# Graph attention with residual and layer norm on eight cores: the tile of the dense rows moves from second to fourth place

### What is the reference?

```python
def _L0_gnn_ref(h, adj, W):
    Wh = h @ W.T
    norms = jnp.linalg.norm(Wh, axis=1, keepdims=True)
    sim = Wh @ Wh.T / (norms * norms.T + EPS)
    mask = (adj > 0) | jnp.eye(N, dtype=bool)
    alpha = jax.nn.softmax(jnp.where(mask, sim, -jnp.inf), axis=1)
    return alpha @ Wh

return _layernorm(x + _L0_gnn_ref(x, adj, L0_gnn_W), axis=-1)
```

### What was edited?

The heavy tile is tile 4 instead of tile 2. The tables by tile (rounds, kept neighbours, blocks) and the order of the rows follow; tile 2 becomes an ordinary tile. The second part of the hub's products, which VectorE makes between the steps of `neighbours(2)`, stands at point 4 there instead of 6: an ordinary tile has points 0 to 4 only.

```diff
-HEAVY = 2
+HEAVY = 4
 HEAVY_ROWS = 78
 HUB_CAP = 5
-ROUNDS = [0, 1, 2, 1, 1, 1, 1, 1, 1]
+ROUNDS = [0] + [1 + (t == HEAVY) for t in range(1, TILES)]
 ONES = [6, 3, 3, 3, 3, 3, 3, 3, 3]
-KEEP = [32, 16, 32, 16, 16, 16, 16, 16, 16]
-QUAD_BLOCKS = [None, 1, 2, 1, 1, 1, 1, 1, 1]
+KEEP = [32] + [16 * (1 + (t == HEAVY)) for t in range(1, TILES)]
+QUAD_BLOCKS = [None] + [1 + (t == HEAVY) for t in range(1, TILES)]
...
                     if i == 2 and parts > 0:
                         products(u, 0)
-                    if i == 6 and t == 1:
+                    if i == (6 if HEAVY == 2 else 4) and t == 1:
                         products(u, 1)
...
-    return np.concatenate([others[:P - HUB], np.arange(HUB), heavy, others[P - HUB:]])
+    ahead = P - HUB + P * (HEAVY - 2)
+    return np.concatenate([others[:P - HUB], np.arange(HUB), others[P - HUB:ahead], heavy, others[ahead:]])
```

### What did one profiled run look like?

One profiled execution on the slowest core, in us unless ns is written; L12 is line 12 of the kernel. 1 busy time (PEld: TensorE's weight loads), 2 busy tenths in 40 slices (PEclk: granted clock), 3 DMA queues, 4 the chain that ended last, 5 costly groups with the idle time before them and its releaser, 6 DMA issues.

```text
span 181.5 us, 3618 instructions; the slowest of 8 cores (176.3 to 181.5 us)
## 1 busy us (share of the span) xinstructions
PE 133.8 (74%) x1168; PEld 96.3 (53%) x1168; DVE 114.4 (63%) x513; ACT 109.2 (60%) x167; POOL 74.3 (41%) x116
## 2 busy tenths in 40 slices
PE   0059994696999699549998995797897697769300
PEld 0048843355587496229776754564764565547100
DVE  6389630752699925094735968478678668744780
ACT  3214983878297795484798699369967632436100
POOL 2000347202600277807400762770781780773530
PEclk9999997569699957955899697559659659999955
DMA  4994999999997899999987899799799220020102
GB/s 153 253 272 144 341 266 323 292 286 293 259 314 228 298 289 275 331 304 293 282 266 245 253 277 287 227 323 319 256 318 354 70 69 29 24 69 2 58 31 70
DMA packets 9374, 41.01 MB, mean 226 GB/s; under 512 B 1623, under 2 KB 3934, under 8 KB 5766
## 3 DMA queue, kind: packets, MB, share of 16 engines
q1 hardware_dynamic: 7382, 36.40, 62.8%
q0 software_dynamic: 1968, 4.33, 9.8%
HBM read 40.73 MB, written 1.05 MB: 230 GB/s over the span
## 4 chain that ended last, share of the span: by engine, by line
DMA 44%; PE 17%; DVE 16%; ACT 7%; issue 7%; another core or an unknown queue 3%; POOL 3%; DVEq 0%; SPq 0%; POOLq 0%; ACTq 0%
DMA adj_sb<-adj 40%; PE v L1212 7%; ACT mask L931 5%; PE words_ps L1130 3%; PE t L1159 3%; DMA adj_sb<-adj_h 2%; DMA gathered_mem<-x,idx 2%; DVE squares_out L730 1%; POOL gathered_mem L502 1%; DVE cand_all L609 1%; PE st_ps L1188 1%; PE v L1274 1%; DVE words_left L614 1%; DVE z L769 1%
## 5 line engine op out<-in xcount | busy, mean ns | idle before, releaser
L931 ACT ACTIVATE mask<-adj_sb,minus_half 128x2048 bf16<-128x2048 int32 (+2 forms) x33 | 63.6, 1941 | 9.4 <-DMA adj_sb<-adj 6.8
L502 POOL DMA_INDIRECT gathered_mem<-x,idx x41 | 42.3, 1033 | 23.7 <-DVE idx L697 11.0
L1212 PE MATMUL v<-wT_sb,gT 128*128 128x256 f32 x156 | 48.8, 466 | 0.3 <-ACT gT L973 0.3
L1212 PEld LDWEIGHTS v<-wT_sb,gT 128*128 128x128 f32 x156 | 34.5, 233 | 7.7 <-issue 1.8
L609 DVE MAX8 cand_all<-words_ps 128x8 f32<-128x64 f32 x64 | 9.2, 217 | 22.1 <-PE words_ps L1130 13.7
L512 POOL TENSOR_TENSOR n_col<-ss,cf_sb 128x4 f32<-128x4 f32 (+2 forms) x9 | 1.8, 197 | 49.4 <-DVEq L731 45.6
L983 ACT ACTIVATE gathered_mem<-v 128x512 f32<-128x512 f32 (+1 forms) x22 | 11.6, 543 | 17.1 <-PE v L1212 10.7
L1130 PE MATMUL words_ps<-packw,mask 128*128 128x8 bf16 x520 | 16.6, 167 | 7.1 <-ACT mask L931 5.9
L1130 PEld LDWEIGHTS words_ps<-packw,mask 128*128 128x128 bf16 x520 | 15.2, 99 | 9.5 <-ACT mask L931 7.8
L1159 PE MATMUL t<-cf_sb,gathered_mem 128*128 128x128 f32 x82 | 16.1, 336 | 3.8 <-DMA gathered_mem<-x,idx 3.8
L973 ACT ACTIVATE gT<-t 128x512 f32<-128x512 f32 (+1 forms) x21 | 11.8, 580 | 10.8 <-PE t L1159 10.5
(11 more groups left out here) (147 smaller groups left out, 222.0 us busy)
## 6 DMA issues: line engine op xcount, KB each, us to landing
adj_sb<-adj SPq DMA_DIRECT2D x28, 1024.0 KB
adj_sb<-adj SPq DMA_DIRECT2D x4, 896.0 KB
x_sb<-xown SPq DMA_DIRECT2D x2, 512.0 KB, 9.7
out<-z SPq DMA_DIRECT2D x8, 128.0 KB, 1.7
gathered_mem<-x,idx POOLq DMA_INDIRECT x41, 8.0
adj_sb<-adj_h SPq DMA_DIRECT2D x1, 512.0 KB
cf_sb<-cf SPq DMA_DIRECT2D x1, 469.0 KB
w_sb<-w SPq DMA_DIRECT2D x1, 256.0 KB, 6.9
```

The costliest lines, as they stand in the source:

```text
L502: pool.indirect_dma_start(out=x_slot(j), out_offset=None, in_=x, in_offset=bass.IndirectOffsetOnAxis(ap=idx[:, j:j + 1].bitcast(U32), axis=0),
L931: act.activation(to, of, ACT.Sign, bias=minus_half[:, :]).then_inc(converted, 1)
L1212: at = pe.matmul(v_ps[p % 2][:, b * D:(b + 1) * D], gT[:, p % 2, b * D + h * P:b * D + (h + 1) * P], wT_sb[:, h, :], start=(h == 0), stop= ...
```

### What were the times without the change?

| what | value |
|---|---|
| time, median of 3 | 182.84 us (181.19 to 185.01) |
| profiled execution, its own time | 183.26 us |
| its span on the slowest core, core 1 | 181.5 us (cores 176.3 to 181.5) |
| busy on core 1: TensorE, VectorE, ScalarE, GpSimd | 133.8, 114.4, 109.2, 74.3 us |
| share of the chain that ended last: DMA, TensorE, VectorE, ScalarE | 44, 17, 16, 7% |
| mean busy share of the 16 DMA engines, 20 to 43 us | 0.95 |
| the same, 43 to 60, 60 to 80, 80 to 100 us | 0.89, 0.98, 0.88 |
| the same, 100 to 120, 120 to 142, 142 to 182 us | 0.89, 0.92, 0.14 |
| SyncE's queue at the adj loads: waited for earlier adj loads (lines 425, 430, 432) | 78.8, 12.0, 2.6 us in total |
| SyncE's queue at line 432: waited for ScalarE's conversions | 0.4 us in total |

### What was expected?

The prediction took the adj stream to bound the kernel until 142 us, with a 40 us tail behind it. Minus 1.5 us for the stream plus 1 us reaching the tail made nearly nothing: 182.3 us, range 179 to 186.5 us.

### Faster or slower?

The edit cost 5.5% of the run time.

The kernel takes 192.84 us after the change (median of 4 runs, 192.45 to 195.63) against 182.85 us before: 1.055 times as long, with a 95% interval of 1.050 to 1.059. The profiled execution took 192.89 us with a span of 191.1 us. Some executions are slow, with one die at a lower granted clock, so each ratio with an interval is of fast executions alone, while the medians are of all that were timed.

What follows compares the result with a forecast made beforehand.

Steps and rivals of the forecast that it cites:

- the lag that the move brings to the tail: After stage 5, 4 us of heavy projection plus some left from VectorE, less 5.2 us won back: 0 to 2 us reach the tail.
- The adj stream bounds the kernel until 142 us: The adj loads, 16.4 us a tile, set the pace until 142 us; heavy-tile lag counts only at the stream or tail.
- Ordinary stages win back about 2.6 us each: Ordinary stages run at 13.8 us against the stream's 16.4 us; two stages before the tail win back 5.2 us.
- VectorE's extra work is 2.8 us: The heavy tile's second round of maxima adds 2.8 us to VectorE, leaving stage 1 for stage 3.
- The heavy projection costs 4 us: The heavy tile's projection stage costs about 4 us over an ordinary one, moving from stage 3 to stage 5.
- The stream wins 1 to 2 us: Lags of start and heavy tile no longer add up, so the adj stream may win 1 to 2 us.
- The other place of the hub's products: Moving the hub's products to another point moves no work of weight.
- The strongest way to a slower end: Stages 3 to 5 already lag 5 us, the heavy projection adds 4; 9 less 5.2 us reach the tail: 187 us.

### Why was the prediction wrong?

The prediction was 182.3 us, no change, in a range of 179 to 186.5 us; the time is 192.84 us. The step that failed is the lag that the move brings to the tail. It was put at 4 us of the heavy projection and some more of VectorE, of which two ordinary stages would win back 5.2 us. The lag at the end of stage 5 was 10 us (135.7 us against 125.8 us), and 0.6 us was won back.

The main cause is a term the prediction did not have. On one die, TensorE's completions reach the other engines late while GpSimd issues indirect gathers, and those that the stage waits for came only about 1 to 3 us after the run of gathers was over; this wait is called the hold here. The heavy tile has eight gathers in a row, and the change moves that run from stage 2 to stage 4. A stage is the time from one tile's list product on TensorE to the next tile's. Stage 4 grew from 13.5 to 20.3 us on the slowest core, and from 12.7 to 13.9 us on a core of the other die. With four of the eight gathers left out the changed kernel took 1.014 times the time before (0.986 to 1.042) instead of 1.055. With all eight kept but a pause in the middle it took 186.55 us against 183.56 us, and stage 4 took 13.5 to 14.9 us on the die concerned. The kernel before, given four useless gathers in stage 4, went from 183.56 to 188.89 us. These runs were made on other chips than the full change, each beside the kernel before.

Point by point:

- *The adj stream bounds the kernel until 142 us, and a lag counts only if it reaches the stream or the tail.* Too simple. Before, the chain of waits ran through the loads up to 43 us and again from 105 to 142 us, and through the engines between. The stream binds up to some lag only: the slowest core took no stage from 4 on in under 13.2 us, before or after, so at most about 3 us a stage can be won against the stream's 16.4. With four useless gathers added, stage 4 was 4.8 to 6.0 us longer on the die concerned, the three stages behind it were together only 0.1 to 1.2 us shorter, and the time rose by 5.3 us. In the kernel after the DMA fell to a share of 0.16 at 136 us, and the last two conversions waited for no load.
- *Ordinary stages win back about 2.6 us each, so 5.2 us of a late lag are regained.* The 2.6 us were the gap between 13.8 us of an ordinary stage and 16.4 us of the stream for a tile. As a gain against the stream it is right, but the kernel before needed it itself: stage 4 began 7 us behind the stream's pace there (97.6 us against 41.5 + 3 x 16.4 = 90.7 us), and three stages were just enough. Nothing was left for more lag. Stages 6 and 7 together took 26.5 us after and 27.1 us before: against the kernel before, 0.6 us regained instead of 5.2.
- *Why the same hold was cheap before.* In stage 2 completions were held about as long (5.6 to 6.2 us against 6.0 to 7.2 us), but five stages stood behind it. With four of those early gathers left out the kernel before took 182.88 us against 184.43 us (0.993, interval 0.982 to 1.003, so perhaps nothing), though stage 2 became 0.9 to 5.4 us shorter. Later stages took part of it back (on one core two of them were 4.4 us longer), and the other die is near: in those runs its slowest core stood at 179.2 us, that of the die concerned at 180.8 us.
- *VectorE's extra work is 2.8 us.* This term was mis-sized. It counted only the second round of words; with the listing of 32 neighbours the extra is 8 us (13.8 against 5.6 us for an ordinary tile). Before, it ran in stage 1 beside TensorE's start products, which ended at about the same time, so taking it away there won nothing: stage 1 took 19.6 us before and 19.9 us after. In stage 3 it filled what the projection had left: 17.4 us became 20.6 us, not 13.5 us (on a core of the other die 18.9 us became 18.2 us). Its own price is small: 5.8 us more of VectorE's work in stage 3 of the kernel before made 1.009 (1.001 to 1.017); the full 8 us were not tried alone.
- *The heavy projection costs 4 us.* Right: stage 5 went from 14.7 to 18.7 us.
- *The stream wins 1 to 2 us, since the two lags no longer add up.* The loads did win, and it bought nothing: the last one was issued at 131 us instead of 134 us, but the last two conversions began at 148.15 us or later, where the last one before began at 141.66 us. The lag had hardly held the loads back: before, they waited 0.4 us in total for conversions.
- *The other place of the hub's products moves no work of weight.* Right: alone it gave 184.70 us against 184.43 us.
- *The strongest way to a slower end, 9 us of lag of which 3.8 reach the tail, 187 us.* The side was right. The lag at the end of stage 5 was larger, 10 us, and hardly anything was regained.

About 3 us of the loss remain by the medians when the hold is cut short, within the noise of those runs. The listing in stage 3 and the projection in stage 5 are what is left to claim them; which takes how much was not separated. On the die without the hold they cost the median core nothing (178.3 us before, 177.9 us after).

The Trainium skill, page "DMA: Bandwidth & Descriptors", section "SWDGE vs HWDGE vs iDMA", says that for a DMA issued from GpSimd a program on its cores computes a pair of descriptors for each operation and appends them to rings in SBUF. In this trace each gather keeps GpSimd busy for 1.0 us, and the next one begins 0.27 us later. That this writing is what holds TensorE's completions back is an idea that no run here shows.

### What carries over to other kernels?

A run of GpSimd gathers is a time in which TensorE's results may be announced late on one die. Where another engine waits for a short product of TensorE, try to break the run up there, or put it where stages with slack follow. Slack against a stream that a kernel needs to catch up is spent already: before moving a heavy piece later, ask what the stages behind it would take if the stream did not bind. And look at the dies apart, as a loss on four cores alone is the loss of the kernel.

### What did the runs show of the hardware?

- On the die concerned, the longest lateness of a TensorE completion was 5.4 to 7.5 us in a run of eight gathers for nearly all cores and kernels (one group of the kernel before with only the hub's products moved showed 8.7 us), mostly 1 to 3 us in a run of four. Inside a run of eight some early completions were announced midway, 1 to 3 us late. On the other die it was 0.0 to 0.1 us, but for a few single records. It was cores 0 to 3 on the first chip and cores 4 to 7 on two others, whatever the granted clock (after the change on the first chip, 0.805 to 0.827 on the die concerned and 0.728 to 0.833 on the other). Why one die and not the other stays open.
- The profile books such a wait as "remote" or "another core or an unknown queue", since nothing that it knows ended just before. Here the release came from the same core.
- A gather of 128 rows, 128 KB, landed 8.0 us after its issue (median before, core 1; most of these ran beside the adj stream). By the fit of the Trainium skill, page "DMA: Bandwidth & Descriptors", section "Anatomy of one DMA — SWDGE (gpsimd) path", it would be 2.0 us and 0.3 us for the bytes, an estimate from the page of 2.3 us. Once the stream had ended, a gather landed 2.8 us after its issue (issued at 160.42 us), near that figure. Beside the stream, at DMA shares of 0.88 to 0.98, the trace differs, and it decides: there a gather is to be priced by the 8.0 us.
